# Four batches instead of two halves ahead of the router, and filler matmuls only at the start

**Profile.** The page is one execution under the profiler, slowest core; times in us unless marked ns, Lnnn a source line. Parts: engine busy times, 40 slices in busy tenths (PEclk is TensorE's granted clock), DMA queues, the critical chain, the costliest instruction groups (busy, mean ns, idle before and its releaser), DMA issues.

```text
span 206.7 us, 3979 instructions
## 1 busy us (share of the span) xinstructions
PE 188.6 (91%) x1507; PEld 136.0 (66%) x1507; DVE 124.1 (60%) x347; ACT 85.2 (41%) x191; POOL 56.4 (27%) x68
## 2 busy tenths in 40 slices
PE   8969699899999989999999995987889999999995
PEld 2445565854566575545778562844579988999975
DVE  2594908739535879897440749799737983231241
ACT  2013183483424322444516531371047755624630
POOL 7488000220332770700952402000470007000000
PEclk9988999999999999999999999999999999999999
DMA  5799910000000000000000000000000000000001
GB/s 185 253 300 433 422 54 2 3 0 0 0 5 0 0 2 0 2 3 0 0 3 0 3 0 0 3 0 0 3 0 2 5 0 0 0 16 25 16 0 51
DMA packets 3842, 9.25 MB, mean 45 GB/s; under 512 B 400, under 2 KB 2576, under 8 KB 3568
## 3 DMA queue, kind: packets, MB, share of 16 engines
q1 hardware_dynamic: 3104, 7.97, 10.6%
q10 hardware_dynamic: 720, 1.03, 1.5%
HBM read 8.48 MB, written 0.52 MB: 44 GB/s over the span
## 4 chain that ended last, share of the span: by engine, by line
PE 49%; DVE 20%; issue 13%; POOL 6%; ACT 5%; DMA 5%; ACTq 1%; POOLq 0%
PE ps L1095 7%; PE ps L1106 7%; DMA wT_sb<-in_wT 5%; PE ps L1126 4%; PE ps L932 4%; POOL hid L401 4%; PE ps L1016 4%; DVE nm L656 3%; PE ps L1071 3%; ACT probs_sb L460 3%; PE ps L943 3%; DVE xn L631 2%; DVE rows L759 2%; PE ps L1084 2%; DVE m L758 2%
## 5 line engine op out<-in xcount | busy, mean ns | idle before, releaser
L401 POOL TENSOR_TENSOR hid<-hid,wb_sb 128x512 f32<-128x512 f32 x16 | 20.1, 1269 | 35.8 <-ACT wb_sb L502 28.1
L656 DVE TENSOR_REDUCE nm<-ps 128x16 f32<-128x1024 f32 x16 | 18.7, 1215 | 11.7 <-PE ps L911 11.7
L531 ACT ACTIVATE wg_sb<-ps,cols_sb 128x130 f32<-128x130 f32 x64 | 18.1, 380 | 12.2 <-PE ps L1095 8.6
L856 PE MATMUL ps<-zeros_b 128*128 128x512 bf16 x67 | 20.6, 438 | 1.0 <-DVE zeros_b L589 1.0
L460 ACT ACTIVATE probs_sb<-ps 128x512 f32<-128x512 f32 x32 | 16.8, 614 | 10.7 <-PE ps L943 10.7
L1037 PEld LDWEIGHTS ps<-wd_sb,hid 128*128 128x128 f32 x144 | 17.5, 192 | 3.9 <-POOL hid L401 2.4
L495 ACT ACTIVATE sg<-ps 128x512 f32<-128x512 f32 x18 | 10.7, 597 | 22.3 <-PE ps L1016 22.3
L1037 PE MATMUL ps<-wd_sb,hid 128*128 128x128 f32 x144 | 18.9, 279 | 1.0 <-POOL hid L401 0.9
L1016 PE MATMUL ps<-xnT,wg_sb 128*128 128x512 f32 x36 | 19.0, 608 | 0.6 <-DVE hid L724 0.4
L1016 PE MATMUL ps<-xnT,wu_sb 128*128 128x512 f32 x36 | 18.4, 592 | 0.0
L723 DVE SCALAR_TENSOR_TENSOR sg<-sg,ps 128x512 f32<-128x512 f32 x18 | 12.2, 680 | 7.5 <-ACT sg L495 7.4
(11 more groups left out here) (135 smaller groups left out, 325.1 us busy)
## 6 DMA issues: line engine op xcount, KB each, us to landing
w_sb<-in_w SPq DMA_DIRECT2D x2, 2048.0 KB, 17.8
wg_sb<-in_wg SPq DMA_DIRECT2D x1, 576.0 KB, 10.9
wu_sb<-in_wu SPq DMA_DIRECT2D x1, 576.0 KB, 11.4
xs<-in_x SPq DMA_DIRECT2D x2, 256.0 KB, 5.7
wT_sb<-in_wT ACTq DMA_DIRECT2D x2, 256.0 KB, 7.0
wd_sb<-in_wd SPq DMA_DIRECT2D x1, 512.0 KB, 10.1
out_x<-xb SPq DMA_DIRECT2D x8, 64.0 KB, 1.5
hid<-in_selection SPq DMA_DIRECT2D x1, 384.0 KB, 10.8
```

What stands on the lines that cost most here:

```text
L401: pool.tensor_tensor(hid0[f][:, c, :], hid0[f][:, c, :], wb_sb[:, c % 2, :], ALU.mult).then_inc(hid0_ready, 1)
L531: ins = act.activation(hid1[e % 2][:, j, :], src, ACT.Gelu, bias=cols_sb[:, C_B1 + NJ * e + j:C_B1 + NJ * e + j + 1])
L656: dve.tensor_reduce(nm[bl][:, qt, :, 0:HG], src, AX.X, ALU.max, negate=True).then_inc(max_ready[h], 1)
L856: pe.matmul(ps[:, bank, :].rearrange("p (i c) -> p i c", c=P), zeros_b[:], zeros_b[:, None, :].broadcast_to([P, 4, P]), start=True, stop=True)
```

**Timings so far.**

| | before |
|---|---|
| time, median of 3 runs | 210.36 us (208.88 to 210.89) |
| the profiled execution: time, span | 208.51 us, 206.7 us |
| busy PE, DVE, ACT, POOL | 188.6, 124.1, 85.2, 56.4 us |
| instructions PE, DVE, ACT, POOL | 1507, 347, 191, 68 |
| chain that ended last | PE 49%, DVE 20%, issue 13%, POOL 6%, ACT 5%, DMA 5% |

**Computes.**

```python
x = x + cross_attention_0(layernorm(x), ctx, tau, delta)       # 16 heads of 8
h = layernorm(x)
g = sigmoid(h @ gate_w + gate_b);  v, i = top_k(g, 2);  v = v / sum(v)
x = x + h + mlp(h, shared) + sum_k v[k] * mlp(h, expert[i[k]]) # mlp: (silu(h @ wg) * (h @ wu)) @ wd
x = x + cross_attention_1(layernorm(x), ctx, tau, delta)
h = layernorm(x)
s = softmax(h @ router_w.T);  val, tok = top_k(s.T, 65)        # by expert, in each batch
y = gelu(h[tok] @ w1 + b1) @ w2 + b2
x = x + scatter_add(tok, y * val)
```

**Patch.** All steps ahead of the router work on one batch (tiles of 128 by 256) instead of a half. Attention buffers (`nm`, `nmT`, `probs`, `att_u`, `att`, `attT`) alternate between two copies by batch; `sg` and `wb_sb` have four copies instead of two. `up0` puts gate and value of two experts side by side in one bank; for the shared expert gate and value come out of one matmul, on the two halves of the partitions. All lists of steps are new: in layer 1 the attention of batches 2 and 3 stands behind the first router. `keep_warm` is left with 16 matmuls, all in front of the first query projection. The first weight load is split in two, the context is loaded once and doubled by ScalarE, the load of delta moves to GpSimd's queue, and the factor 1/sqrt(8) moves into the exponential, which shortens `delta_parts` and `tau_heads`.

```diff
-            def up0(n, *banks):
-                f, i = divmod(n, NC0 + 1)
+            def up0(n, bank):
+                b, i = divmod(n, NC0 + 1)
                 c = (NC0, *range(NC0))[i]
                 e = slice(2 * c, 2 * c + 2)
-                claim(banks, gu_ready, n + 1)
+                claim([bank], gu_ready, n + 1)
...
-                for k, w in enumerate((wg_sb, wu_sb)):
-                    ins = pe.matmul(ps[:, banks[k], :], w[:, e, :].rearrange("d e i -> d (e i)"), xnT[f][:],
+                for k, w in enumerate((wg_sb, wu_sb) if i else (wg_sb,)):
+                    ins = pe.matmul(ps[:, bank, k * S:(k + 1) * S], w[:, e, :].rearrange("d e i -> d (e i)"), xnT[b][:],
                                     start=True, stop=True)
                 ins.then_inc(up0_done, 1)
...
-            act.dma_start(wT_sb[:, 0], wT[:, 0]).then_inc(ld_wT[0], 16)
-            act.dma_start(yT[:].rearrange("p b e c -> p (b e c)")[:, 0:B * S2], delta.partition_broadcast(P)).then_inc(ld_delta, 16)
+            act.dma_start(wT_sb[:, 0, 0:2], wT[:, 0, 0:2]).then_inc(ld_wT[0], 16)
+            act.dma_start(wT_sb[:, 0, 2:4], wT[:, 0, 2:4]).then_inc(ld_wT[2], 16)
...
-                (keep_warm, 17, 7), (project_v, 0, 7), (project_k, 0, 6), (keep_warm, 5, 5), (project_v, 1, 5),
-                (project_k, 1, 4), (turn_x, 0, 0, 3), (keep_warm, 2, 2), (project_q, 0, 0, 7), (keep_warm, 4, 6),
-                (scores, 0, 0, 0, 0), (scores, 0, 0, 1, 4), (turn_max, 0, 0, 0, 3), (keep_warm, 2, 2),
...
-                (scores, 1, 1, 0, 0), (scores, 1, 1, 1, 4), (turn_max, 1, 1, 0, 3), (keep_warm, 1, 2),
-                (turn_x, 3, 0, 3), (keep_warm, 2, 2), (router, 0, 3), (scores_T, 1, 1, 0, 4), (turn_max, 1, 1, 1, 3),
-                (turn_scores, 0, 2), (less_max, 1, 1, 0, 4), (scores_T, 1, 1, 1, 0), (less_max, 1, 1, 1, 0),
-                (keep_warm, 1, 6), (values, 1, 1, 0, 7), (keep_warm, 3, 6), (values, 1, 1, 1, 6),
-                (turn_values, 1, 1, 0, 7), (turn_values, 1, 1, 1, 6), (keep_warm, 5, 5), (turn_att, 1, 1, 7),
-                (keep_warm, 2, 6), (project_out, 1, 1, 7), (keep_warm, 3, 6), (turn_slots, 0, 6), (keep_warm, 10, 5),
-                (gather, 0, 0, 7, 6), (turn_x, 3, 1, 5), (gather, 0, 1, 4, 3), (router, 1, 7), (up1, 0, 0, 6, 5),
+                (keep_warm, 12, 7), (project_k, 0, 7), (keep_warm, 2, 6), (project_v, 0, 6), (keep_warm, 1, 5),
+                (turn_x, 0, 0, 5), (keep_warm, 1, 4), (project_q, 0, 0, 5), (project_v, 1, 4), (turn_x, 0, 1, 5),
+                (scores, 0, 0, 0), (turn_x, 0, 3, 7), (turn_x, 0, 2, 5), (project_q, 0, 1, 5), (project_q, 0, 2, 7),
...
+                (down0, 3, 3, 7), (down0, 3, 4, 7), (turn_x, 3, 1, 6), (down0, 3, 5, 7), (router, 0, 6),
+                (down0, 3, 6, 7), (down0, 3, 7, 7), (down0, 3, 8, 7), (turn_scores, 0, 6), (turn_x, 2, 2, 5),
+                (project_q, 1, 2, 7), (scores, 1, 2, 0), 
+                (turn_x, 2, 3, 7), (project_q, 1, 3, 7), (scores, 1, 3, 4),
+                (turn_max, 1, 2, 3), (scores_T, 1, 2, 0), (less_max, 1, 2, 0),
+                (turn_max, 1, 3, 7), (scores_T, 1, 3, 4), (less_max, 1, 3, 4), (values, 1, 2, 3),
+                (values, 1, 3, 7), (turn_values, 1, 2, 6), (turn_values, 1, 3, 7),
+                (turn_slots, 0, 5), (turn_att, 1, 2, 6), (turn_att, 1, 3, 7), (project_out, 1, 2, 6),
+                (project_out, 1, 3, 7), (gather, 0, 0, 5, 4), (gather, 0, 1, 7, 6),
```

```diff
-                (score_max, 1, 1, 1, 4), (router_softmax, 0, 3), (router_scores, 0), (choose_start, 0, 2),
-                (choose_round, 0, 0), (choose_round, 0, 1), (choose_round, 0, 2), (choose_round, 0, 3),
-                (choose_round, 0, 4), (choose_round, 0, 5), (choose_round, 0, 6), (choose_round, 0, 7),
-                (normalise_att, 1, 1, 0, 7), (normalise_att, 1, 1, 1, 6), (choose_end, 0), (residual, 2, 1, 7),
...
+                (stats, 2, 2), (normalise, 3, 1), (normalise, 2, 2), (router_softmax, 0, 6), (router_scores, 0),
+                (residual, 1, 3, 7), (choose_start, 0, 6), (stats, 2, 3), (choose_round, 0, 0), (choose_round, 0, 1),
+                (normalise, 2, 3), (score_max, 1, 2, 0), (choose_round, 0, 2), (choose_round, 0, 3),
+                (score_max, 1, 3, 4), (choose_round, 0, 4), (choose_round, 0, 5), (choose_round, 0, 6),
+                (choose_round, 0, 7), (choose_end, 0), (normalise_att, 1, 2, 6), (normalise_att, 1, 3, 7),
```

More of the change, by code:

```diff
@@ L107, in build @@
         sel = sel_b[:].rearrange("r (j c) -> r j c", j=NC0)
[L109 to L121, removed]
+        xs = [sb(f"xs{b}", [P, QT, D]) for b in range(B)]
+        xn = [sb(f"xn{b}", [P, QT, D]) for b in range(B)]
+        xb = [sb(f"xb{b}", [P, QT, D]) for b in range(B)]
+        xnT = [sb(f"xnT{b}", [P, S]) for b in range(B)]
+        bn6 = [sb(f"bn6{b}", [P, QT, 6]) for b in range(B)]
+        mv = [sb(f"mv{b}", [P, QT, 2]) for b in range(B)]
+        veps = [sb(f"veps{b}", [P, QT]) for b in range(B)]
+        rstd = [sb(f"rstd{b}", [P, QT]) for b in range(B)]
+        mhalf = sb("mhalf", [P, QT])
+        q32 = [sb(f"q32{b}", [P, S]) for b in range(B)]
         k32 = sb("k32", [P, B, S2])
-        tau_s = sb("tau_s", [P, B])
         tau_head = sb("tau_head", [P, B, HG])
@@ L127, in build @@
         v_blk = [v[:, :, :, 0:2 * (DK + 1)].rearrange("p b j (e d) -> p b j e d", e=2) for v in v_pad]
-        att = sb("att", [P, TH, H, DK])
-        att_flat = att[:].rearrange("p t e d -> p (t e d)")
+        att_sb = sb("att_sb", [P, 2, QT, H, DK])
+        att = [att_sb[:, i] for i in range(2)]
+        att_flat = att_sb[:].rearrange("p i q e d -> p (i q e d)")
         head_c = att_flat[:, 0:HG * S2].rearrange("p (e k) -> p e k", e=HG)
-        dl_tmp = att_flat[:, HG * S2:HG * S2 + B * S2].rearrange("p (b k) -> p b k", b=B)
+        dl_rest = att_flat[:, HG * S2:HG * S2 + B * S2].rearrange("p (b k) -> p b k", b=B)
         dl_half = sb("dl_half", [P, B, S2], BF16)
@@ L136, in build @@
         head_rows = sb("head_rows", [P, B, HG, S2])
[L137 to L161, removed]
+        nm = [sb(f"nm{i}", [P, QT, NG, RG]) for i in range(2)]
+        nmT = [sb(f"nmT{i}", [P, S]) for i in range(2)]
+        probs = [sb(f"probs{i}", [P, NP, S]) for i in range(2)]
+        att_u = [sb(f"att_u{i}", [P, TOK]) for i in range(2)]
+        rsum = [sb(f"rsum{i}", [P, QT, H]) for i in range(2)]
+        attT = [sb(f"attT{i}", [P, S]) for i in range(2)]
+        lg = sb("lg", [P, QT, E0])
+        th = sb("th", [P, QT, E0])
+        sig = sb("sig", [P, QT, E0])
+        top8 = sb("top8", [P, QT, 8])
+        top_ix = sb("top_ix", [P, QT, 8], U32)
+        top_ixf = sb("top_ixf", [P, QT, 8])
+        vsum = sb("vsum", [P, QT])
+        vrec = sb("vrec", [P, QT])
+        vnorm = sb("vnorm", [P, QT, 2])
+        pick = sb("pick", [P, QT, 2, E0])
+        wgt = sb("wgt", [P, QT, E0])
+        wgt_rest = sb("wgt_rest", [P, QT, E0])
+        wgt_parts = sb("wgt_parts", [P, QT, 2 * PARTS, E0], BF16)
+        wgtT = [sb(f"wgtT{i}", [NROWS, S], BF16) for i in range(2)]
+        sg = [sb(f"sg{i}", [P, S]) for i in range(NG0)]
+        wb_sb = sb("wb_sb", [P, NG0, S])
+        hid0 = [sb(f"hid0{h}", [P, NC0 + 1, BH, S]) for h in range(NH)]
         rmax = sb("rmax", [P, TH])
@@ L180, in build @@
         W1H = QT * BH * SLOTS
-        free0 = [hid0[h][:].rearrange("p c s -> p (c s)") for h in range(NH)]
+        free0 = [hid0[h][:].rearrange("p c b s -> p (c b s)") for h in range(NH)]
         sel32 = free0[0][0:NROWS, 0:NC0 * P]
@@ L185, in build @@
         xsel = sb("xsel", [P, E1, BH, CAP])
-        dl_rest, dl_head = (xsel[:].rearrange("p e b c -> p (e b c)")[:, i * B * S2:(i + 1) * B * S2]
-                            .rearrange("p (b k) -> p b k", b=B) for i in range(2))
+        xsel_flat = xsel[:].rearrange("p e b c -> p (e b c)")
+        dl_head, ctx_once = (xsel_flat[:, i * B * S2:(i + 1) * B * S2].rearrange("p (b k) -> p b k", b=B) for i in range(2))
         yT = sb("yT", [P, BH, E1, CAP])
@@ L235, in build @@
         v_ready = sem("v_ready")
[L236 to L250, removed]
+        q_done = sem("q_done")
+        q_ready = sem("q_ready")
+        s1_done = sem("s1_done")
+        max_ready = sem("max_ready")
+        nmT_done = sem("nmT_done")
+        nmT_ready = sem("nmT_ready")
+        s2_done = sem("s2_done")
+        probs_ready = sem("probs_ready")
+        av_done = sem("av_done")
+        att_u_ready = sem("att_u_ready")
+        att_u_turned = sem("att_u_turned")
+        att_ready = sem("att_ready")
+        attT_done = sem("attT_done")
+        attT_ready = sem("attT_ready")
+        wo_done = sem("wo_done")
         gate_done = sem("gate_done")
@@ L326, in clear @@
                 link(pool.memset(mhalf[:], -0.5))
-                for i in range(BH):
+                for i in range(2):
                     link(pool.memset(nm[i][:], 0.0))
@@ new lines, in exp, with att_u_copy @@
+            def exp(l, b, r, bank):
```

(118 more changed lines are left out.)

640 lines of the change are left out of this document (321 added, 319 removed).

**Outcome.** New time over old: 1.0087, so slower.

| | before | after |
|---|---|---|
| time, median of 20 runs each | 210.59 us (208.47 to 212.42) | 211.76 us (210.55 to 213.16) |
| ratio, 95% interval | | 1.0087 (1.0060 to 1.0113) |
| span of the profiled execution | 206.7 us | 209.2 us |
| busy PE, DVE, ACT, POOL | 188.6, 124.1, 85.2, 56.4 us | 183.3, 140.6, 92.6, 65.0 us |

The account below looks back on a forecast made before the run. TensorE was taken to bound the kernel up to the router, VectorE from there to the gather. The sum 15.6 + 1 - 7.4 - 2 gave about 7 us off 210.4: 203 us, range 195 to 211.

Parts of the forecast that it names:

- TensorE bounds the kernel where the change acts: From 12.4 us to the first half's router at 129 us, TensorE was said to be busy 108.3 of 116.6 us.
- 15.6 us earlier at the router: Ahead of the router: 6.1 us filler, 2.0 us value matmuls, half of 8.3 us idle, some 3.5 us moved behind.
- The earlier start: At the start: splitting the first weight load may let the projections begin about 1 us sooner.
- The halved tiles cost fixed time on VectorE and ScalarE: Smaller tiles add fixed time on both engines; 2 us allowed for what reaches the path.
- Behind the router some of this comes back, 7.4 us.: Router to gather, VectorE the limit: maxima of two batches 4.9 us, second residuals, statistics and normalisations about 2.5 us.
- Filler removed there frees nothing, as it stood in waits.: Behind the router: taking out 6.2 us of TensorE filler was said to gain no time.
- the case for slower: Without filler, half clock for roughly 13 us behind the router; doubled small instructions eat the gain; near 215 us, chance 0.12.
- Everything from the gather on keeps its work.: From the gather to the end, 55 us: the work was said to stay the same.

**Why the prediction was wrong.**

Forecast was 203 us, 7 us faster, as a sum of a gain ahead of the first router and a smaller loss behind it. Measured were 211.76 us against 210.59, slower by a ratio of 1.0087 (1.0060 to 1.0113).

**The main cause: a collision that the new order of VectorE's list opened.** In the changed kernel GpSimd's multiplication of the one-hot tile (128 by 2,080, 3.67 us) starts 0.07 us ahead of VectorE's last normalisation. The first of that pair's instructions then takes 3.68 us instead of 0.35. TensorE waits 2.6 us for the pair, and behind the pause its granted clock is 0.50 from 154 to 160 us, at the second router and the first expert matmuls. With one wait added, so that the multiplication starts behind the normalisation, and nothing else changed, the kernel took 206.0 us: 5.75 us less by the medians (5.0 by the ratios), and 0.985 of the kernel before. With the collision left in and 17 filler matmuls put into the pauses there, so that the clock stayed at 1.00, it took 209.2 us. So some 2.6 to 3.1 us are the wait itself and about 2.5 the half clock. In the old kernel the same exchange of two steps alone cost 3.8 us (214.25 against 210.47). The Trainium skill (SBUF — State Buffer, "Who interferes with whom") states that VectorE in a 2-port mode and GpSimd want the same pair of ports, that whoever issues first has it for the whole instruction, and that the other blocks fully. The same section of the Trainium skill names `tensor_scalar`, which the normalisation uses, among the operations that can enter such a mode. By that rule an instruction of VectorE that starts behind GpSimd's is held to its end, and the traces agree: in the changed kernel the first of the pair started 0.07 us behind the multiplication and ended at 151.50 us, 0.08 us after it; in the old kernel with the two steps exchanged the first of four started 0.16 us ahead of the multiplication and took 0.33 us, the second started 0.10 us behind it and took 3.69. That the normalisation ran in a 2-port mode no run shows.

The collision is a little over half of the miss. With it taken away the kernel was 1.5% faster than before, where 3.5% had been forecast; the other 4 us or so lie ahead of the router.

Step by step:

- *"TensorE bounds the kernel where the change acts" and "15.6 us earlier at the router", with about 1 us more from the start.* The direction was right and the size too large: the router came 9.2 us sooner. From the first scores to the router the stretch fell by 7.9 us, from 110.7 to 102.9: 4.1 of filler, 1.5 of idle time and 2.3 of other work. Half of the 8.3 us of idle time was to be filled; it fell to 6.8. Work other than filler was to fall by 5.5 us (the shared expert's value matmuls, and projections and scores that moved behind the router) and fell by 2.3 (98.4, which is 102.43 less 4.05 of filler, to 96.05). The gate and value matmuls, 2.0 us of that 5.5, kept TensorE busy for 33.8 us instead of 33.2, though one per half was saved: that tiles of half the size cost TensorE time was not in the sum. (The four terms of the 15.6 add up to 15.75.)
- *The earlier start.* The forecast put the first projection at 12.4 us; in the old kernel the first stood at 7.5 us, and the one at 12.4 was that of layer 1. With the weight load split, the first key projection came at 6.1 instead of 8.4 us and the first value projection at 9.1 instead of 7.5. The first scores came 1.3 us sooner (16.99 against 18.30), but at 18.18, 18.26 and 18.66 us in three other kernels with the same start. That the start gained 1 us is not shown.
- *"The halved tiles cost fixed time on VectorE and ScalarE"; 2 us were allowed.* One step was tried: with 5.2 us taken off VectorE's gate-times-value step, the stretch ahead of the router shortened by 1.9 us. The whole is not measured; in that stretch VectorE is busy 8.8 us more than before and GpSimd 10.0.
- *"Behind the router some of this comes back, 7.4 us."* For what was named (maxima, residuals and statistics of two batches between the rounds of choosing) this is near: with the collision taken away, the stretch from the router to the first expert matmul takes 31.3 us against 25.1, 6.2 more, and VectorE is busy 6.4 us more in it. This is the step that failed most: what it left out is the collision, and with it the changed kernel lost 11.7 us behind the router (9.7 up to the first expert matmul, 2.0 behind). The sum counted the work that moved on VectorE, not what GpSimd would run beside it.
- *"Filler removed there frees nothing, as it stood in waits."* It freed nothing, and it was not free to take away either. The old kernel without the 45 filler matmuls behind its first projections took 214.1 us against 210.0, with a granted clock of 0.80 between router and experts. The sum gave the clock no price behind the router, and ahead of it counted all 6.1 us of filler as won; in that same run the stretch ahead of the router took 112.7 us against 110.7, at a clock of 0.97. In the new list the clock was 1.00 there without filler. Only the case for slower mentioned the clock.
- *"Everything from the gather on keeps its work."* It kept its work and not its time: 54.5 us against 52.6, by the half clock at its start; 52.4 us once the pause was gone.
- *The case for slower* (holes, the half clock for some 13 us of work, the doubled number of small instructions, 215 us) named the clock, which fell to 0.50 for some 6 us. It missed what made the long hole.

What stays open: how the 3.2 us by which TensorE's other work ahead of the router missed the forecast come about. The two lists do not hold quite the same work in that stretch (12 of 144 records of `down0` now stand behind the router, and the query projections of three batches behind the first scores), and no run took the cost of the smaller matmuls alone.

**What to carry to other kernels.**

When a list of steps is reordered, look at which long GpSimd instruction becomes free to start earlier, and what VectorE does in the next microseconds: here two exchanged steps cost 3.8 us in one kernel, and one added wait won 5.0 to 5.75 us in the other. A maximum far above the median in the durations of one line (3,683 against 346 ns here) is a quick sign of it. And before filler is taken out, find the longest pause that it stood in: shortening that pause held the clock here as well as filler did, and gave back the pause too.

**What the runs showed of the hardware.**

- An instruction of VectorE that usually takes 0.35 us took 3.68 us when a GpSimd multiplication of 3.67 us had started 0.07 us ahead of it; GpSimd's own time did not change (3.67 with the collision, 3.68 without). In the old kernel, one that started 0.16 us ahead of the multiplication took 0.33 us, and the next, 0.10 us behind it, 3.69. The one that started second waited for the other's end.
- The wait was seen the other way round too: in the changed kernel a GpSimd instruction of usually 0.22 us, started at 146.21 us while VectorE compared a one-hot tile (145.71 to 146.92), took 0.78 us.
- The granted clock after a pause fell to 0.50 or stayed at 1.00, and one pause decided it: TensorE idle for 2.6 us ahead of the second router's work gave 0.50 from 154 to 160 us, while in the same list with that pause gone, and the waits of about 1 us before it left as they were, the clock was 1.00 from 20 us to the end.
- At the start 15 more filler matmuls changed nothing that four runs show: the kernel took 206.01 us with them and without them.
